# A two-layer decoder: the structural bias made once beside the scatter, one-row products folded away, expert weights expanded in pairs

## What was changed

- The structural bias of all 16 tiles is made in the dispatch phase, in 4 groups of 8 sequences, by 12 operations of VectorE on 512 columns each. The ids come in 20 broadcast loads of 256 KB, two groups at a time, and ScalarE casts them. The token rows are read back when the scatter and the bias are both done. The second stage reads its tile's columns; the loads, the cast and the 19 small operations of each round are gone.
- One-row products (a row of ones times a bias row) go: the value bias of the cross attention is folded into its output bias in the prologue, the shared bias into the experts' bias, the router's bias is added by VectorE where the logits were copied. Those of bv0, bo1 and bf2 stay.
- The weights of the experts are expanded by products of 64 rows in place of 128, for two groups at a time, one in each half of the array's rows, with 1.0 in the table in place of 0.5.
- In the first stage, the product with w_o2 is placed behind the key and value products of the cross attention.

```diff
@@ prologue
+            link = Chain(dve, s.link)
+            for n in range(2):
+                link(dve.tensor_tensor(k.b2_exp1[:, :], k.b2_exp1[:, :], k.sb2[:, n * D:(n + 1) * D], ALU.add))
+            dve.wait_ge(s.bo_ps, 1)
+            dve.tensor_tensor(k.bo1, k.bo1, k.bank[0][0][0:1, 0:D], ALU.add)
...
+            pe.matmul(k.bank[0][0][0:1, 0:D], vec(k, "L1_xattn_bv"), k.wo1x, start=True, stop=True).then_inc(s.bo_ps, 1)
@@ first_tensor
     if back:
-        pe.wait_ge(s.o1_done, back.n)
-        pe.matmul(b.bank[2][:, 0:P], b.o1T, k.w_o2[:, :], start=True, stop=True).then_inc(s.o2_ps, 1)
-
         pe.matmul(b.bank[3][:, P:2 * P], k.wk0, b.xcT[:, P:2 * P], start=True, stop=True)
         pe.matmul(b.bank[3][:, 0:P], b.xcT[:, P:2 * P], k.wv0, start=True, stop=False)
         pe.matmul(b.bank[3][:, 0:P], k.ones[0:1, :], k.bv0, start=False, stop=True).then_inc(s.kv_ps, 1)
+        pe.wait_ge(s.o1_done, back.n)
+        pe.matmul(b.bank[2][:, 0:P], b.o1T, k.w_o2[:, :], start=True, stop=True).then_inc(s.o2_ps, 1)
@@ dispatch
+class KeyIds:
+    def __init__(self, k):
+        self.area = experts_memory(k)[1].rearrange("p e j d -> p (e j d)")
+        self.t1, self.t2 = [k.little[1][:, TILES * D + n * 512:TILES * D + (n + 1) * 512] for n in range(2)]
...
+    def ids(self, g):
+        return self.area[:, g % 2 * 2560:(g % 2 + 1) * 2560]
...
+def load_ids(sp, k, s, keys, g):
+    for f, name in enumerate(IDS):
+        src = k.A[name].rearrange("(g b) s -> g (b s)", g=BIAS_GROUPS)[g].partition_broadcast(P)
+        sp.dma_start(keys.field(g, f).bitcast(I32), src).then_inc((s.even_ids_in, s.odd_ids_in)[g % 2], 16)
+
+def structural_bias(dve, link, k, keys, g, s):
+    if g:
+        dve.wait_ge(s.bias_done, g)
+    dve.wait_ge(s.ids_cast, g + 1)
+    bias = cut(k.bias_all[:, g * 512:(g + 1) * 512], SEQ)
+    t1, t2 = cut(keys.t1, SEQ), cut(keys.t2, SEQ)
...
+    dve.tensor_tensor(bias, key(ENTITY), query(ENTITY), ALU.is_equal)
+    link(dve.scalar_tensor_tensor(t1, key(EDGE), 0.0, along(keys.q_edge[:, g * 8:g * 8 + 8], SEQ), ALU.not_equal, ALU.max))
+    dve.tensor_tensor(t2, key(TIME), query(TIME), ALU.is_equal)
+    link(dve.scalar_tensor_tensor(bias, t1, 1.5, bias, ALU.mult, ALU.add))
+    dve.tensor_tensor(t1, key(KIND), query(KIND), ALU.is_equal)
+    link(dve.scalar_tensor_tensor(bias, t2, 0.5, bias, ALU.mult, ALU.add))
+    dve.tensor_tensor(t2, key(FIELD), query(FIELD), ALU.is_equal)
+    link(dve.scalar_tensor_tensor(bias, t1, 0.8, bias, ALU.mult, ALU.add))
+    dve.scalar_tensor_tensor(t1, key(FIELD), 0.0, along(keys.q_pad[:, g * 8:g * 8 + 8], SEQ), ALU.is_equal, ALU.add)
+    link(dve.tensor_tensor(bias, bias, t2, ALU.add))
+    link(dve.tensor_scalar(keys.t1, keys.t1, -3e38, 10.0, ALU.mult, ALU.mult))
+    dve.tensor_tensor(bias, bias, t1, ALU.add).then_inc(s.bias_done, 1)
...
+            for g in range(BIAS_GROUPS):
+                if g >= 2:
+                    sp.wait_ge(s.bias_done, g - 1)
+                load_ids(sp, k, s, keys, g)
+
+            sp.wait_ge(s.bias_done, BIAS_GROUPS)
             sp.wait_ge(k.scattered, 16 * 2 * TILES)
...
             dve.tensor_copy(k.idx[:, :], slotF).then_inc(s.slots_done, 1)
...
+            for g in range(BIAS_GROUPS):
+                structural_bias(dve, link, k, keys, g, s)
+
+        @block.scalar
+        def _(act):
+            for g in range(BIAS_GROUPS):
+                act.wait_ge((s.even_ids_in, s.odd_ids_in)[g % 2], 16 * 5 * (g // 2 + 1))
+                act.activation(keys.ids(g), keys.ids(g).bitcast(I32), ACT.Copy).then_inc(s.ids_cast, 1)
@@ second_sync, second_pool: the loads and the cast of ids go
@@ second_tensor
-    def unit_weights(q, bank):
+    def unit_weights(q, banks):
         for m in range(4):
-            w = slice((4 * q + m) * P, (4 * q + m + 1) * P)
-            mm = pe.matmul(x.bank[bank][:, m * P:(m + 1) * P], k.sel[:, w], x.cwT, start=True, stop=True)
-        mm.then_inc(s.cwx_ps, 1)
+            for half in range(2):
+                rows, at = slice(half * E1, (half + 1) * E1), (4 * (q + half) + m) * P
+                mm = pe.matmul(x.bank[banks[half]][:, m * P:(m + 1) * P], k.sel[rows, at:at + P], x.cwT[rows, :],
+                               start=True, stop=True)
+                if m == 3:
+                    mm.then_inc(s.cwx_ps, 1)
...
-        pe.matmul(x.bank[1][:, 0:E1], x.x5T, k.w_router[:, :], start=True, stop=False)
-        pe.matmul(x.bank[1][:, 0:E1], k.ones[0:1, :], k.brt, start=False, stop=True).then_inc(s.rt_ps, 1)
+        pe.matmul(x.bank[1][:, 0:E1], x.x5T, k.w_router[:, :], start=True, stop=True).then_inc(s.rt_ps, 1)
...
-        pe.matmul(d.bank[1][:, P:2 * P], d.cT, k.wv1, start=True, stop=False)
-        pe.matmul(d.bank[1][:, P:2 * P], k.ones[0:1, :], k.bv1, start=False, stop=True).then_inc(s.kvE_ps, 1)
+        pe.matmul(d.bank[1][:, P:2 * P], d.cT, k.wv1, start=True, stop=True).then_inc(s.kvE_ps, 1)
...
         pe.wait_ge(s.cwT_done, E.n)
-        unit_weights(0, 1)
         pe.wait_ge(s.shid_done, E.n)
-        unit_weights(1, 2)
+        unit_weights(0, (1, 2))
...
         pe.wait_ge(s.hid_done, 4 * E.u + 3)
-        unit_weights(2, 3)
         pe.wait_ge(s.g_done, 4 * E.u + 1)
-        unit_weights(3, 1)
+        unit_weights(2, (3, 1))
...
-        pe.matmul(y, k.ones[0:2, :], k.sb2[:, :], start=False, stop=False)
@@ second_vector
-        link(dve.tensor_copy(x.lg, x.bank[1][:, 0:E1]))
+        link(dve.tensor_tensor(x.lg, x.bank[1][:, 0:E1], k.brt[:, :], ALU.add))
...
-        structural_bias(dve, link, k, d, N, s)
         dve.wait_ge(s.E.scored, N.n)
-        link(narrow_masked(dve, n, d.bias))
+        link(narrow_masked(dve, n, N.tile(k.bias_all)))
```

More of the change, by code:

```diff
@@ L48 @@
 VECTORS = ["L0_xattn_b_q", "L0_xattn_b_k", "L1_attn_ln1_g", "L1_attn_ln1_b", "L1_attn_ln2_g", "L1_attn_ln2_b",
-           "L1_xattn_bq", "L1_xattn_bk", "L1_attn_b1", "L1_ffn_b1", "L1_ffn_sb1"]
+           "L1_xattn_bq", "L1_xattn_bk", "L1_xattn_bv", "L1_attn_b1", "L1_ffn_b1", "L1_ffn_sb1"]
 VEC_ROWS = {"L1_attn_b1": 4, "L1_ffn_b1": M1, "L1_ffn_sb1": 4}
@@ L93, in shape_tables @@
         for q in range(P):
-            sel[EPB * m + q // H1::E1, m, q] = 0.5
+            sel[EPB * m + q // H1::E1, m, q] = 1.0
     return t, sel.reshape(2 * E1, M1 * P)
@@ L185, in decoder_kernel @@
         k.b2_exp1 = sb("b2_exp1", D, rows=E1)
[L186 to L190, removed]
+        k.sb2 = sb("sb2", 2 * D, rows=E1)
+        k.rows = sb("rows", 3 * D, rows=1)
+        k.bv0, k.bo1, k.bf2 = [k.rows[:, n * D:(n + 1) * D] for n in range(3)]
+        k.brt = sb("brt", E1)
+        k.ones = sb("ones", P, rows=1)
         k.vec = sb("vec", VEC_N)
@@ L194, in decoder_kernel @@
         k.table_load = sb("table_load", 3)
+        k.bias_all = k.little[1][:, 0:TILES * D]
         k.qid_all = sb("qid_all", 5 * BATCH)
@@ L243 @@
 class PrologueSems:
-    used = 8
+    used = 10
     def __init__(self, sems):
         (self.loaded, self.packed, self.cols_ps, self.cols_done, self.zeroed, self.ids_f, self.ids_dup,
-         self.zero_out) = sems[:self.used]
+         self.zero_out, self.bo_ps, self.link) = sems[:self.used]
 def prologue(nc, k, s):
@@ L283, in prologue @@
              (k.b2_exp1[:, :], A["L1_ffn_b2"]),
-             (k.sb2[:, :], A["L1_ffn_sb2"]),
+             (k.sb2[:, :], A["L1_ffn_sb2"].rearrange("e d -> (e d)").partition_broadcast(E1)),
              (k.bv0, A["L0_xattn_b_v"].unsqueeze(0)),
-             (k.bv1, A["L1_xattn_bv"].unsqueeze(0)),
              (k.bo1, A["L1_xattn_bo"].unsqueeze(0)),
              (k.bf2, A["L1_attn_b2"].unsqueeze(0)),
-             (k.brt, A["L1_ffn_router_b"].unsqueeze(0))]
+             (k.brt[:, :], A["L1_ffn_router_b"].partition_broadcast(P))]
     loads += [(raw[:, n * D:(n + 1) * D], A[w]) for n, w in enumerate(squares)]
@@ L352, in _ @@
             mm.then_inc(s.cols_ps, 1)
+            pe.wait_ge(s.cols_done, 1)
+            pe.matmul(k.bank[0][0][0:1, 0:D], vec(k, "L1_xattn_bv"), k.wo1x, start=True, stop=True).then_inc(s.bo_ps, 1)
 class FirstSems:
@@ L808 @@
 class DispatchSems:
-    used = 24
+    used = 28
     def __init__(self, sems):
@@ L816, in __init__, with field @@
          self.count1, self.total1, self.gain1, self.thr1, self.step1, self.counts, self.totals, self.sums,
-         self.offsets) = sems[:self.used]
+         self.offsets, self.even_ids_in, self.odd_ids_in, self.ids_cast, self.bias_done) = sems[:self.used]
 RADIX_STEPS = 9
+BIAS_GROUPS = 4
+IDS = ["itok_BxS2_1_31", "itok_BxS2_0_63", "itok_BxS2_0_127", "itok_BxS2_0_7", "itok_BxS2_0_3"]
+FIELD, ENTITY, TIME, KIND, EDGE = range(5)
+class KeyIds:
+    def __init__(self, k):
+        self.area = experts_memory(k)[1].rearrange("p e j d -> p (e j d)")
+        self.t1, self.t2 = [k.little[1][:, TILES * D + n * 512:TILES * D + (n + 1) * 512] for n in range(2)]
+        self.q_edge, self.q_pad = [k.little[1][:, TILES * D + 1024 + n * BATCH:TILES * D + 1024 + (n + 1) * BATCH]
```

(36 more changed lines are left out.)

## The program it belongs to

```python
x = ln(x + L0_attn(x))          # 16 heads of 64, rotary, causal, two output projections, own norm
x = ln(x + L0_xattn(x, ctx))    # one head of 128, keys and values from ctx
x = ln(x + L0_ffn(x))           # 16 experts, top 2, capacity 320, and 2 shared experts
x = ln(x + L1_attn(x))          # 16 heads of 8, rotary, causal, gelu block
x = ln(x + L1_xattn(x, ctx))    # 16 heads of 8, scores + structural bias
x = ln(x + L1_ffn(x))           # 64 experts of width 32, top 8, and 2 shared ones

# L1_xattn; role_ids and token_type_ids are the same input
bias = eq(field) + eq(entity) + 0.5 * eq(time) + 0.3 * eq(kind) + 1.5 * has_edge + 0.5 * eq(kind)
pad_mask = is_pad[:, :, None] | is_pad[:, None, :]
scores = einsum('bihd,bjhd->bhij', Q, K) * SCALE + where(pad_mask, -inf, bias)[:, None]
out = einsum('bhij,bjhd->bihd', softmax(scores), V) @ Wo.T + bo      # V = ctx @ Wv.T + bv

# L1_ffn
probs = softmax(xf @ router_w + router_b)                # top 8, renormalised to cw
routed = sum_e cw[:, e] * (silu(xf @ w1[e] + b1[e]) @ w2[e] + b2[e])
shared = sum_s (silu(xf @ sw1[s] + sb1[s]) @ sw2[s] + sb2[s])
```

## Baseline

| | |
|---|---|
| time before, median of 3 | 1470.3 us (1461.46 to 1471.31) |
| profiled execution, its own time and span | 1466.24 us, span 1464.2 us |
| busy share of the span | PE 71%, PEld 56%, DVE 60%, ACT 38%, POOL 21% |
| first stage, 35 to 555 us | DVE busy 315.2 of 520.0 us, PE 398.3, granted clock 0.88 |
| scatter, 641 to 684 us | POOL busy 31.3 of 43.0 us, DVE 0.5, PE 0 |
| second stage, 840 to 1440 us | DVE busy 461.0 of 600.0 us, PE 493.3, granted clock 0.88 |
| one-row products in the chain of waits, one round of the second stage | router (L1343) 0.61 us, values (L1364) 0.41 us |
| one indirect transfer on GpSimd | scatter (L881) 980 ns mean, gather of the second stage (L1241) 1092 ns median |

### One profiled run, no edit

How to read it: one execution, slowest core, us unless ns; L and a number is a source line. 1 busy time by engine, 2 the same in 40 slices (tenths; PEclk the granted TensorE clock), 3 DMA queues, 4 the chain that set the end, 5 groups by cost and what they waited for, 6 DMA issues and landing times. The chain is left out here.

```text
span 1464.2 us, 21846 instructions
## 1 busy us (share of the span) xinstructions
PE 1033.5 (71%) x8319; PEld 823.3 (56%) x8319; DVE 881.6 (60%) x2549; ACT 560.7 (38%) x1401; POOL 303.1 (21%) x329
## 2 busy tenths in 40 slices
PE   1777787777778763110884578888888888888877
PEld 0465665556566552100663466666666777676666
DVE  0556666655666655630112577778787878777773
ACT  0243443444344341000232354444445555455543
POOL 1211112221111210035001122222222222222111
PEclk9998889988888985555997588898999989898989
DMA  8000000000000005403111000000000000000100
GB/s 275 1 1 1 1 2 1 1 1 1 1 1 2 1 1 168 90 4 84 27 32 44 4 14 15 12 15 15 10 13 12 15 16 15 15 15 15 12 3 4
DMA packets 39250, 35.18 MB, mean 24 GB/s; under 512 B 4470, under 2 KB 34240, under 8 KB 38766
## 3 DMA queue, kind: packets, MB, share of 16 engines
q1 hardware_dynamic: 33760, 26.98, 7.2%
q0 software_dynamic: 2048, 2.78, 1.1%
q10 hardware_dynamic: 3342, 4.06, 0.9%
HBM read 26.77 MB, written 8.45 MB: 24 GB/s over the span
## 5 line engine op out<-in xcount | busy, mean ns | idle before, releaser
L480 POOL TENSOR_TENSOR work<-work 128x512 f32<-128x512 f32 x64 | 81.5, 1277 | 263.6 <-DVE work L706 263.6
L402 POOL TENSOR_TENSOR work<-work,table 128x1 f32<-128x1 f32 x96 | 53.4, 556 | 356.2 <-DVE work L397 356.2
L631 ACT ACT_TABLE_LOAD x81 | 103.9, 1283 | 1.4
L413 DVE SCALAR_TENSOR_TENSOR work<-bank,table 128x512 f32<-128x512 f32 x64 | 42.7, 688 | 79.1 <-PE bank L529 74.6
L449 ACT ACTIVATE work<-bank 128x512 f32<-128x512 f32 x96 | 52.5, 596 | 84.6 <-PE bank L442 84.6
L1020 DVE TENSOR_TENSOR small<-small,bank 128x320 f32<-128x320 f32 x16 | 7.8, 488 | 123.6 <-ACT small L1074 123.6
L1308 PE MATMUL bank<-work,early 128*128 128x128 f32 x512 | 73.5, 288 | 7.8 <-ACT work L1455 7.8
L442 PE MATMUL bank<-table,work 128*128 128x128 f32 x384 | 54.6, 289 | 31.1 <-POOL work L434 16.3
L1455 ACT ACTIVATE work<-bank,vec 128x128 f32<-128x128 f32 x256 | 73.2, 424 | 0.1
L1308 PEld LDWEIGHTS bank<-work,early 128*128 128x128 f32 x512 | 65.2, 199 | 13.2 <-ACT work L1455 11.1
L518 PE MATMUL bank<-table,work 128*128 128x128 f32 x256 | 40.9, 296 | 39.7 <-DVE work L706 38.4
(11 more groups left out here) (311 smaller groups left out, 2731.8 us busy)
## 6 DMA issues: line engine op xcount, KB each, us to landing
work<-in_itok_BxS SPq DMA_DIRECT2D x80, 64.0 KB, 4.8
work<-in_L_ffn_ew SPq DMA_DIRECT2D x2, 2048.0 KB
x_slots<-work SPq DMA_DIRECT2D x1, 2560.0 KB, 10.1
y_slots<-work SPq DMA_DIRECT2D x16, 128.0 KB, 1.8
early<-in_L_attn_W_qkv ACTq DMA_DIRECT2D x1, 1536.0 KB
early<-in_sel SPq DMA_DIRECT2D x1, 1024.0 KB
out<-x_all SPq DMA_DIRECT2D x16, 64.0 KB, 1.5
sw<-in_L_ffn_sw ACTq DMA_DIRECT2D x3, 256.0 KB
```

The source lines that it names most:

```text
L402: pool.tensor_tensor(b.rstd, b.ve, k.minus_half, ALU.pow).then_inc(rstd_ready, 1)
L480: pool.tensor_tensor(front.b.ra[:, w], front.b.ra[:, w], front.b.rb[:, w], ALU.add).then_inc(s.roped, 1)
L631: act.activation(k.table_load[:, n:n + 1], k.minus_half, function)
```

## A guess before measuring

It took each of three stretches to have its own limit: VectorE's wait for the w_o2 product, the scatter, and TensorE's chain to the scores. The sum 14 + 3 - 17 + 0.5, about +1 us, gave 1471 us, range 1451 to 1487.

## Measured

Change in run time: +0.48%.

| | before | after |
|---|---|---|
| time, median of 15 | 1465.15 us (1461.11 to 1471.31) | 1472.51 us (1470.42 to 1475.44, and one of 3013.94) |
| ratio, 95% interval | | 1.0048 (1.0035 to 1.0062) |
| profiled execution, span | 1464.2 us | 1469.3 us |

The kernel became 0.5% slower. One of the 15 executions after took 3013.94 us and is left out of the ratio. The predicted time was 1471 us. Measured again beside the experiments, the kernel before took 1466.95 us and 1467.48 us, so a difference between an experiment and the changed kernel can be off by some 2 us.

A forecast was written before the change was run, and what follows sets the result against it.

The forecast's parts named there:

- +0.5 elsewhere: The kernel's tail and start: together +0.5 us.
- The swap: First stage, 15 steady rounds: the product with w_o2 lands 0.95 us later, no wait is filled; +14 us.
- round lengths of 32.5 and 39.5 us: Steady rounds taken as about 32.5 us in the first stage and about 39.5 us in the second.
- The scatter: Dispatch phase: the bias, 33 us, fits on idle VectorE before the last scatter; slower descriptor writing adds 3 us.
- The second stage: 16 rounds: 0.3 us at once from the early bias, the rest as TensorE comes earlier; 1.05 us a round, -17 us.
- The paired expansion: Second stage: paired weights halve 2 x 2.05 us of TensorE, but VectorE limits behind the scores; no gain counted.
- the strongest on the slower side: Second stage, before the transposes: TensorE idles about 2 us, its clock halves, 1.5 us a round lost: 1495 us; slower 0.30.

## Looking back

### Why the prediction was right, and which of its terms were off

The forecast was 1471 us: 1470.3 us, the median of three executions before, and a sum of +14 us in the first stage, +3 in the scatter, -17 in the second stage and +0.5 elsewhere, about +1. The kernel took 1472.5 us. That the level agrees within 2 us is in part luck: over 15 executions the kernel before took 1465.2 us, so the change is 7 us where about 1 was forecast. The main cause: placing the product with w_o2 behind the key and value products costs the first stage 18 to 20 us (19.8 us against the kernel before), and this outweighs the 18.0 us that the second stage gives. With that order alone put back the kernel took 1451.3 us, 1.1% less than before.

**The swap, forecast +14 us, measured +18 to 20.** The mechanism was right: o1 had been evicted already, so nothing was filled, and VectorE's statistics waited 2.95 us for the product where they had waited 1.90. The term was too small twice. It was read as the span of the three products between two starts, 0.95 us; the product starts later by that much, but it also takes 0.11 us longer itself, and the wait grew by 1.05 us (15.9 us in 15 rounds). And the forecast took the rest of the round as fixed. The wait for the attention scores is 3.7 us at full TensorE clock and 4.6 to 4.9 us when part of that stretch is at 1.2 GHz; this happened in 6 of 15 rounds before and in 11 after, 4.6 us more. The forecast's round lengths of 32.5 and 39.5 us are 31.8 and 39.0 us in the mean; no term rests on them. With 8 products nobody reads in TensorE's idle time of that stage there were no long waits, and the stage was 8 us shorter.

**The scatter, forecast +3 us, measured +1.9.** The bias did fit, ending 7 us ahead of the last scatter. The price of a call beside VectorE's work was taken from the gathers of the second stage (1.09 us). Here 12 of the 32 calls took 1.01 to 1.03 us and one 1.09 us, all while VectorE ran, against 0.97 before, and the first took 1.67 us against 1.21; the 32 calls took 32.6 us together against 31.3. The other 0.6 us lie between the last call and the first transpose of the experts. The Trainium skill, page GPSIMD Engine Reference, section 1. Specifications, says that GpSimd shares its SBUF interfaces with VectorE and meets contention with operations of two SBUF inputs. The trace agrees in part: the calls went back to 0.97 us once the bias had ended, but seven calls beside its first operations took 0.97 to 0.99 us too.

**The second stage, forecast -17 us, measured -18.0 (16.4 in 15 rounds, 1.6 behind them).** The forecast said that making the bias early gives only 0.3 us a round and that the rest comes from the one-row products. The division was borne out. With the router's, values' and shared experts' one-row products folded away in the kernel before, and the bias left in the rounds, the kernel took 1451.4 us, 16 us less, and the stage's 15 rounds took 19.1 us less. With the whole change but the expert weights expanded as before, a round is 37.93 us in place of 38.2: 0.3 us, though 3.8 us a round of VectorE's work are gone. VectorE now waits 3.51 us for the scores instead. The size of the term was right in part by luck: in that kernel the 15 rounds took 22.7 us less than before, more than forecast, and the paired expansion took 6.3 us of it back, which the sum had at nothing.

What the forecast did not see is how strongly the parts depend on each other through TensorE's clock. Made early in the kernel before, with nothing else changed, the bias made it 15 us slower (1481.7 us), 10.7 us of it in the rounds of the second stage: VectorE got its 3.8 us back as a wait, and in rounds of 41.1 us the first 8 us ran at a granted clock of 0.50, in rounds of 38.7 us at 0.64. The rounds of 38.7 us are 0.3 us shorter than the short ones before, as forecast; the loss is in the long ones, which have 13.7 to 13.9 us at 1.2 GHz in place of 8 to 9. With two one-row products of 1.02 us put back into the changed kernel, it took 1511.8 us, 39 us more: 13.3 to 13.8 us of a round ran at half clock in place of 7.2, at its start and, in 7 of 14 rounds, in the transposes too, which then took 3.4 to 3.6 us where they take 2.17 at full clock. Why the clock rises or falls in one round and not in the next was not isolated.

**The paired expansion.** The forecast gave it no gain, since VectorE is the limit behind the scores, and that held: from the masked read (VectorE's read of the scores with the bias) to the end of GpSimd's scaling of the probabilities every kernel took 10.85 us in each round but the last. The pairs do run beside each other: the two products of a pair start within 0.01 us, and 16 records take 1.16 us where they took 2.05, a little less than the halving that was forecast. The Trainium skill, page TensorE: Matmul & The Clock Gate, section Part 3: Packing small matmuls — row/col tiling, says that products on different row groups run concurrently in the array; the trace agrees. The danger that the forecast named as the strongest on the slower side came true in part: it said that about 2 us of idle time ahead of the transposes, in place of 1.1 (0.7 to 0.9 us by the trace), halves the clock for 1.5 us a round. The idle time became 2.05 us, and 4 of 14 rounds lost 1.4 to 1.5 us. With the wide expansion put back the idle time was 0.93 us, no round lost it, and the kernel took 1466.7 us, 5.8 us less. Four more products nobody reads, which cut the idle time to 1.16 us, did the same. The Trainium skill, page TensorE: Matmul & The Clock Gate, section A second HAM failure mode: psum-queue depth-cycling, tells of a kernel whose short idles between groups of products make the clock swing between its levels; the trace agrees, with a fall of the clock behind idle times of 2.05 us.

### What to carry to other kernels

Price a move by the wait it feeds: three small products ahead of the one that VectorE waits for cost 18 to 20 us, while 61 us of VectorE's work taken out of the rounds gave 0.3 us a round, as the scores that it needs next end no earlier. When work is taken off TensorE, look at the idle time that it leaves and at the granted clock behind it. Test each part of a change alone and in company: the early bias cost 15 us alone, and in company with the folded one-row products a round was 0.3 us shorter.

### What the runs showed of the hardware that was not expected

- Idle time of 2.05 us on TensorE was followed by products at 1.2 GHz in 4 of 14 rounds, and in 7 of 14 with two one-row products put back; idle times of 0.5 to 1.25 us at the same place in none.
- The granted clock differs between rounds that run the same operations: with the bias alone made early one execution had rounds of 38.7 and of 41.1 us, with a mean clock of 0.64 and 0.50 in their first 8 us.
- Work nobody reads made the kernel faster: 8 such products in each round of the first stage and 4 more in each of the second gave 13 us of 1472.
- Two products of 64 rows, one in each half of the array's rows, start within 0.01 us of each other: 16 records took 1.16 us, and 2.05 us with 128 rows each.
